# One gathered column of eight replaced by one-hot matmuls in layer 2 of a graph network

## What was changed

The first seven columns of a chunk are gathered as before. For the eighth, the whole table (3125 rows as 125 partitions x 25 rows x 128 values) is loaded into SBUF once. Per chunk, TensorE spreads the 128 source numbers over the partitions, VectorE compares them with the 25 node numbers of each partition (125 x 3200 comparisons, the tile HOT), TensorE adds up 25 matmuls of HOT with the table in PSUM, and ScalarE copies the 128 x 128 result into G. The comparison runs two chunks ahead; HOT has one buffer. Beside this, two small copies into MSG go from VectorE to ScalarE, the scaling of the scores moves into the exponential, and the tile XI has one buffer instead of two.

```diff
+                self.gathered = C - 1 if layer == 2 else C
...
-                        self.XI = [self.wide(f"XI{b}", 64) for b in range(2)]
+                        self.XI = [self.wide("XI", 64)] * 2
...
-                        wait(act, self.expanded, t - 1)
+                        wait(act, self.expanded, t)
...
-                    for c in range(C):
+                    for c in range(self.gathered):
...
                 if self.layer == 2:
-                    wait(v, self.exps_ready, t + 1)
+                    wait(v, self.sent, t * 2 + 2)
...
-                    st.do(nc.vector.tensor_copy(self.MSG[:, FE:R, 1:1 + C], self.EX[b][:, 1, :, :]))
+                    if self.layer == 0:
+                        st.do(nc.vector.tensor_copy(self.MSG[:, FE:R, 1:1 + C], self.EX[b][:, 1, :, :]))
...
-                st.do(nc.vector.tensor_copy(self.MSG[:, :, 0:1], SC[1 - b][:, 0:R, C:C + 1]))
+                if self.layer != 2:
+                    st.do(nc.vector.tensor_copy(self.MSG[:, :, 0:1], SC[1 - b][:, 0:R, C:C + 1]))
...
             def factors(self, act, t, n, b, first):
+                if self.layer == 2:
+                    wait(act, self.scanned, t)
+                    nc.scalar.activation(self.MSG[:, :, 0:1], SC[1 - b][:, 0:R, C:C + 1], ACT.Copy)\
+                      .then_inc(self.sent, 1)
...
-                    nc.scalar.activation(self.EX[b][:, 1, :, :], self.ARG[:, 1, :, :], ACT.Exp)\
+                    nc.scalar.activation(self.EX[b][:, 1, :, :], self.ARG[:, 1, :, :], ACT.Exp, scale=1.0 / D ** 0.5)\
                       .then_inc(self.exps_ready, 1)
+                    wait(act, self.exps_ready, t + 1)
+                    nc.scalar.activation(self.MSG[:, FE:R, 1:1 + C], self.EX[b][:, 1, :, :], ACT.Copy)\
+                      .then_inc(self.sent, 1)
...
+                            if first:
+                                sp.dma_start(KV[N, :, :], kv_tab[0:NODES, :].rearrange("(p k) f -> p k f", k=K))\
+                                  .then_inc(kv_in, 16)
...
+                    @block.tensor
+                    def _(pe):
+                        wait(pe, cast, 2)
+                        wait(pe, kv_in, 16)
+
+                        def spread_sources(t):
+                            wait(pe, hot, t)
+                            nc.tensor.matmul(SPREAD[:, 0:P], SRC_F[:, t:t + 1].to_broadcast([P, P]), IDENT[:, :],
+                                             start=True, stop=True).then_inc(src_spread, 1)
+
+                        spread_sources(0)
+
+                        def step(t, n, b, first, last):
+                            wait(pe, hot, t + 1)
+                            if not last:
+                                spread_sources(t + 1)
+                            wait(pe, placed, t)
+                            for k in range(K):
+                                ins = nc.tensor.matmul(PICK[:, 0:128], HOT[N, k, :], KV[N, k, :], start=(k == 0),
+                                                       stop=(k == K - 1))
+                            ins.then_inc(picked, 1)
+                        all_chunks(step)
...
+                        def place(t, b):
+                            wait(act, picked, t + 1)
+                            wait(act, e.scanned, t - 1)
+                            nc.scalar.activation(e.G[0][b][:, C - 1, :], PICK[:, 0:128], ACT.Copy).then_inc(placed, 1)
+
                         def step(t, n, b, first, last):
                             if first:
                                 e.turn(act, t, n, b, True)
+                                place(0, 0)
                             e.factors(act, t, n, b, first)
                             if not last:
                                 e.turn(act, t + 1, n + b, 1 - b, False)
+                                place(t + 1, 1 - b)
                             e.store_rows(act, t, n, b, first)
...
+                        def compare(t):
+                            wait(v, src_spread, t + 1)
+                            wait(v, picked, t)
+                            nc.vector.tensor_tensor(HOT[N, :, :], SPREAD[N, 0:P].unsqueeze(1).to_broadcast([NP, K, P]),
+                                                    NODE_F[N, :].unsqueeze(2).to_broadcast([NP, K, P]), ALU.is_equal)\
+                              .then_inc(hot, 1)
+
+                        compare(0)
...
                         def scores(t, n, b, first):
...
+                            wait(v, placed, t + 1)
...
-                            st.then(nc.vector.tensor_scalar(e.LG[:, :, 0:C], e.LG[:, :, 0:C], 1.0 / D ** 0.5, -5.0,
-                                                            ALU.mult, ALU.max))
...
-                            nc.vector.tensor_scalar(e.ARG[:, 1, :, :], e.LG[:, :, 0:C], 5.0, None, ALU.min)\
-                              .then_inc(e.args_ready, 1)
+                            nc.vector.tensor_scalar(e.ARG[:, 1, :, :], e.LG[:, :, 0:C], -5.0 * D ** 0.5, 5.0 * D ** 0.5,
+                                                    ALU.max, ALU.min).then_inc(e.args_ready, 1)
 
                         def step(t, n, b, first, last):
                             e.expand(v, t, n, b, first)
+                            if first:
+                                compare(1)
                             scores(t, n, b, first)
                             e.sums(v, t, n, b, first, e.G[0][b][:, :, 64:128])
+                            if not isinstance(t, int) or t + 2 < NCH:
+                                compare(t + 2)
```

More of the change, by code:

```diff
@@ L667, in __init__ @@
                 self.max_carried = self.sem("max_carried")
+                if layer == 2:
+                    self.sent = self.sem("sent")
                 self.copied_out, self.weighted = self.sem("copied_out"), self.sem("weighted")
@@ L786, in load_indices @@
                     for g in range(len(self.tables)):
-                        wait(sp, self.rows_in[g][b], n * (16 * C))
+                        wait(sp, self.rows_in[g][b], n * (16 * self.gathered))
                 for name, source in self.indices.items():
@@ L814, in sums @@
                 H, FE, R = self.H, self.FE, self.R
-                st = Steps(v, self.b_steps, t * (2 + (self.weights and self.layer > 0)))
+                st = Steps(v, self.b_steps, t * (1 if self.layer == 2 else 2))
                 wait(v, self.decays_ready, (t + 1) * self.n_decays())
                 if self.layer == 2:
-                    wait(v, self.exps_ready, t + 1)
+                    wait(v, self.sent, t * 2 + 2)
                 if weight is None:
@@ L1132, in edges_2 @@
                 e = Edges(ctx, 2, [(kv_tab, 128, "src")], {"src": src_ap})
+                N = slice(0, NP)
+                SRC = sb("SRC", [P, J], I32, ctx)
+                SRC_F = sb("SRC_F", [P, NCH], F32, ctx)
+                NODE, NODE_F = sb("NODE", [P, K], I32, ctx), sb("NODE_F", [P, K], F32, ctx)
+                KV = sb("KV", [P, K, 128], F32, ctx)
+                HOT = sb("HOT", [P, K, P], F32, ctx)
+                SPREAD, PICK = e.bank("SPREAD"), e.bank("PICK")
+                src_in, kv_in, numbered, cast = e.sem("src_in"), e.sem("kv_in"), e.sem("numbered"), e.sem("cast")
+                src_spread, hot, picked, placed = e.sem("src_spread"), e.sem("hot"), e.sem("picked"), e.sem("placed")
                 with nc.Block() as block:
@@ L1135, in _ @@
                     def _(sp):
+                        sp.dma_start(SRC[:, :], src_ap).then_inc(src_in, 16)
                         def step(t, n, b, first, last):
@@ L1142, in _ @@
                     def _(pool):
+                        nc.gpsimd.iota(NODE[:, :], [[1, K]], base=0, channel_multiplier=K).then_inc(numbered, 1)
                         e.first_rows(pool, q2_tab)
                         e.gathers(pool)
+                    @block.tensor
[17 more added lines that the diff above has]
+                        all_chunks(step)
                     @block.scalar
@@ L1162, in _ @@
                         e.constants(nc.vector)
-                        wait(v, e.ready, e.N_READY)
+                        wait(v, numbered, 1)
+                        nc.vector.tensor_copy(NODE_F[:, :], NODE[:, :]).then_inc(cast, 1)
+                        wait(v, src_in, 16)
+                        nc.vector.tensor_copy(SRC_F[:, :], SRC[:, :].rearrange("p (t c) -> p t c", c=C)[:, :, C - 1])\
+                          .then_inc(cast, 1)
+                        wait(v, cast, 2)
+                        wait(v, e.ready, e.N_READY)
+                        def compare(t):
[5 more added lines that the diff above has]
+                        compare(0)
                         def scores(t, n, b, first):
-                            st = Steps(v, e.a_steps, t * 3)
-                            wait(v, e.rows_in[0][b], (n + 1) * (16 * C))
+                            st = Steps(v, e.a_steps, t * 2)
+                            wait(v, e.rows_in[0][b], (n + 1) * (16 * e.gathered))
```

(1 more changed line is left out.)

## The program it belongs to

```python
q = (feats @ Wq + bq).reshape(n, H, D)
k = (feats @ Wk + bk).reshape(n, H, D)
v = (feats @ Wv + bv).reshape(n, H, D)
score = jnp.sum(k[src] * q[dst], axis=-1)
score = jnp.exp(jnp.clip(score / SCALE, -5.0, 5.0))      # SCALE = sqrt(64), H = 4, D = 16
wv = jax.ops.segment_sum(v[src] * score[..., None], dst, num_segments=n)
z = jax.ops.segment_sum(score, dst, num_segments=n)
wv = wv / (z[..., None] + 1.0)
```

## Where the time went without the edit

| | |
|---|---|
| median of the runs | 5992.06 us |
| the profiled execution, its own time | 6000.94 us |
| its span in the profile | 5999.1 us |
| VectorE (DVE) busy | 3557.7 us, 59% |
| GpSimd (POOL) busy | 3788.6 us, 63% |
| TensorE (PE) busy | 2708.1 us, 45% |
| ScalarE (ACT) busy | 1956.5 us, 33% |

### Profiler output for the unedited kernel

How to read it: one execution, slowest core, us unless ns; L and a number is a source line. 1 busy time by engine, 2 the same in 40 slices (tenths; PEclk the granted TensorE clock), 3 DMA queues, 4 the chain that set the end, 5 groups by cost and what they waited for, 6 DMA issues and landing times. The chain is left out here.

```text
span 5999.1 us, 49069 instructions
## 1 busy us (share of the span) xinstructions
PE 2708.1 (45%) x12353; PEld 2188.3 (36%) x12353; DVE 3557.7 (59%) x5306; ACT 1956.5 (33%) x3175; POOL 3788.6 (63%) x3569
## 2 busy tenths in 40 slices
PE   1555555555389999999999520000000610000001
PEld 0333333333278888888888420000000410000000
DVE  4655666666479999999999645555555532222223
ACT  0544554554224444444344212222222311111111
POOL 5555555555377777777777266666666057777774
PEclk8877788788689999999999655555555855555555
DMA  7555655565278888888888333333332632121111
GB/s 277 194 190 187 200 196 187 197 198 186 91 295 317 314 313 316 308 314 317 315 313 313 87 88 95 97 94 97 97 99 81 271 122 54 48 50 48 49 49 38
DMA packets 393537, 1064.66 MB, mean 177 GB/s; under 512 B 140390, under 2 KB 163490, under 8 KB 352228
## 3 DMA queue, kind: packets, MB, share of 16 engines
q1 hardware_dynamic: 229156, 753.21, 33.8%
q0 software_dynamic: 107840, 167.64, 11.1%
q10 hardware_dynamic: 56448, 142.93, 7.0%
HBM read 671.77 MB, written 391.75 MB: 177 GB/s over the span
## 5 line engine op out<-in xcount | busy, mean ns | idle before, releaser
L1361 PE MATMUL COLS<-CF,XF 128*128 128x256 f32 x6272 | 1485.3, 379 | 5.6 <-DVE XF L1469 5.6
L1361 PEld LDWEIGHTS COLS<-CF,XF 128*128 128x128 f32 x6272 | 1134.6, 190 | 129.8 <-DVE XF L1469 6.0
L777 POOL DMA_INDIRECT G<-xl_tab,IDX_src x784 | 758.9, 968 | 613.9 <-issue 386.6
L893 ACT ACTIVATE OUT<-SC 128x576 f32<-128x576 f32 (+3 forms) x392 | 573.3, 1462 | 1494.7 <-issue 803.1
L777 POOL DMA_INDIRECT G<-rel_tab,IDX_rel x784 | 800.0, 1020 | 411.4 <-issue 271.3
L1688 PE MATMUL CP<-IDENT,LROW 128*68 128x128 f32 (+1 forms) x12 | 3.4, 422 | 2236.5 <-DVE SM L1809 1142.7
L777 POOL DMA_INDIRECT G<-kv_tab,IDX_src x784 | 739.6, 943 | 357.0 <-issue 286.9
L1328 POOL DMA_INDIRECT G<-x_tab,SRC x784 | 758.7, 968 | 236.7 <-issue 217.0
L1688 PEld LDWEIGHTS CP<-IDENT,LROW 128*68 128x68 f32 (+1 forms) x12 | 1.5, 158 | 2237.6 <-DVE SM L1809 1143.5
L830 DVE TENSOR_TENSOR MSG<-G,EW 128x512 f32<-128x512 f32 x98 | 100.0, 1020 | 816.3 <-DMA G<-rel_tab,IDX_rel 807.2
L1000 PE MATMUL WK<-B2R,ONER 128*128 128x512 f32 x392 | 250.4, 639 | 600.6 <-ACT WKV L1051 493.2
(11 more groups left out here) (262 smaller groups left out, 5717.7 us busy)
## 6 DMA issues: line engine op xcount, KB each, us to landing
SHB<-ea9t SPq DMA_DIRECT2D x196, 1024.0 KB
wkv_tab<-WKV SPq DMA_DIRECT2D x98, 1024.0 KB
WKV<-wkv_tab SPq DMA_DIRECT2D x98, 1024.0 KB
scan<-OUT ACTq DMA_DIRECT2D x196, 288.0 KB
scan<-OUT ACTq DMA_DIRECT2D x98, 576.0 KB
rel_tab<-YS SPq DMA_DIRECT2D x25, 2048.0 KB
RAW<-spread SPq DMA_DIRECT2D x196, 256.0 KB
spread_q<-ZQ SPq DMA_DIRECT2D x98, 512.0 KB
```

The source lines that it names most:

```text
L777: pool.indirect_dma_start(out=self.G[g][b][:, c, :], out_offset=None, in_=tab, in_offset=bass.IndirectOffsetOnAxis(ap=self.IDX[which][b][: ...
L893: nc.scalar.activation(self.OUT[b][:, :, 0:WD], SC[b][:, 0:WD, 1:1 + C].rearrange("p r j -> p j r"), ACT.Copy).then_inc(self.copied_out, 1)
L1361: nc.tensor.matmul(acc, XF[b][:, k, edges_], CF[:, k, :], start=(k == 0), stop=False)
```

## Expected

VectorE was taken to become the limit: 9.0 us busy plus 1.5 us of handovers, 10.5 against 11.3 us per chunk. With 0.3 us charged for late starts, 98 x 0.5 - 5 = about 45 us less: 5947 us, range 5900 to 6085.

## On the chip

The kernel now needs 1.6% more time.

The changed kernel takes 6080.30 us (median of 8 runs, 6068.17 to 6132.99) against 5991.45 us of the kernel before (10 runs): 1.0157 times the time, 95% interval 1.0133 to 1.0182, or 89 us more.

What follows compares the result with a forecast made beforehand.

Steps and rivals of the forecast that it cites:

- 25 small matmuls of about 5.5 us: TensorE's picking per chunk in layer 2: about 5.5 us, hidden behind the 7 us VectorE needs between two comparisons.
- the sum itself: VectorE per chunk in layer 2: 6.1 - 0.6 + 3.5 = 9.0 us busy, plus about 1.5 us of handovers, 10.5 us.
- The comparison at 3.5 us: Added VectorE operation over 3200 elements per chunk, priced at about 3.5 us from a 4096-element one of 4.415 us.
- GpSimd paces the kernel before: Layer 2 before: eight gathers cost about 10 us of each 11.3 us chunk, plus about 1.5 us waiting at its boundary.
- GpSimd stops being the limit: Layer 2: one gather fewer saves 1.25 us, GpSimd needs about 8.7 us per chunk plus its boundary; VectorE becomes the limit.
- Three small operations off VectorE: Layer 2, per chunk: three operations of at most 0.27 us each leave VectorE, about 0.6 us in all.
- Late starts of VectorE: Layer 2: VectorE instructions start up to 1.9 us late with no releaser shown; 0.3 us per chunk charged.
- the strongest way to a slower kernel: Late starts stay and all fall on VectorE: some 2 us, 12.4 us per chunk, about 6100 us; chance of slower 0.39.
- 5 us for loading the table: Layer 2: a single charge of 5 us for loading the table.

## Review

### Why the prediction was wrong

The main cause of the slow-down is a wait that the change brings in: one buffer of one-hot values, written by the comparison on VectorE (3.49 us) and read by the picking on TensorE (25 matmuls per chunk, 7.65 us on average), with a matmul that spreads the source numbers over the partitions between them. The three follow one another (11.95 us with their handovers), and a chunk takes 11.92 us where it took 11.22 us before: 68 us in 97 chunks. A second buffer, with the gathers left out of both kernels, took the wait away and 193.7 us with it (6150.55 to 5956.85 us). With the gathers in place the second buffer brought half of the chunks to 9.94 us, but in the others TensorE reported the picking done 8.5 us late on average, and the kernel took 6113.22 us. The other 21 us of the 89 are the start of the layer, which waits for the table that the picking reads.

- *The failed step: 25 small matmuls of about 5.5 us, hidden behind the 7 us that VectorE needs between two comparisons.* They took 7.1 to 8.5 us, and with the spreading ahead of them 8.2 us on average, while VectorE's work between two comparisons took 6.5 us. The price was read from a row in which four operations had taken 1.04 us, in proportion 6.5 us for 25 and 5.5 us only by the 0.21 us between their starts; those were transposes, with one TensorE instruction each. A float32 matmul is two instructions: 4900 records for 98 x 25. The trace of the kernel before has such matmuls right behind that row, four of them in eight records:

```profile
4647.24 1.94 PE L1719 MATMUL PO<-W,AT 64*125 64x64 f32 x8 [0.68 <-ACT AT L1750]
```

At the 1.2 GHz of these rows 50 records would take 10.7 us; the granted clock of 0.78 (mean over the layer) brought it down to 7.65 us. Only at 2.4 GHz throughout would they take 5.6 us, and the loop about 9.9 us, an estimate from the spacing of the records. The Trainium skill says in "FP8 and Floating Point Precision", Matmul Precision, TensorE Precision Notes, that true FP32 takes 4 passes through the array; as an estimate from that page, with each pass taken as one clock per column, 25 x 4 x 128 columns at 1.2 GHz are 10.7 us, and the spacing of the records at 1.2 GHz, 0.213 us, agrees.

- *With that, the sum itself, 9.0 us busy and 1.5 us of handovers, 10.5 us per chunk.* It has no term for the comparison's wait for the picking, which was taken to be hidden. Of VectorE's work alone it was close: 9.1 us busy per chunk (894.5 us in 98), and 9.99 us per chunk with the wait taken away (two buffers, no gathers).
- *The comparison at 3.5 us*: 3.492 us. Right.
- *GpSimd paces the kernel before, with about 1.5 us per chunk of waiting at its boundary*: right only in part. The 11.22 us per chunk are a mean of two kinds: 57 chunks take 10.04 us on average, about the 10 us of eight gathers, and 40 chunks 12.91 us. Those are the chunks with late starts of VectorE, in which its instructions start up to 1.9 us after all that the profile shows them to wait for. As an estimate, 97 x (11.22 - 10.04) = some 115 us of the time before lay in the late starts. The changed kernel has none of them, and is slower all the same.
- *GpSimd stops being the limit*: right. With no gather at all the kernel took 1.0151 times the time before, with seven 1.0157. From scan to scan it is 11.92 us with and without them. So the gathers that were left cost nothing by then. The eighth one, put back beside the picking, did add 156 us, but 137 us of that were late reports of TensorE (below), and the median chunk stayed at 12.0 us.
- *Three small operations off VectorE, 0.6 us*: alone, with eight gathers and no picking, they changed nothing (0.9999 times before, 0.9988 to 1.0009). There 43 chunks without late starts took 9.84 us, still the pace of eight gathers, and 54 with late starts 12.17 us.
- *Late starts of VectorE, 0.3 us per chunk left, 2 us in the strongest way to a slower kernel*: there are none in the changed kernel, where no register or semaphore instruction of VectorE takes over 0.5 us (from 3510 to 4550 us; 300 do in the kernel before). The time came out near that of the strongest way (6100 us), but not by it: that is luck.
- *5 us for loading the table*: the start of the layer grew by 21 us, as the first comparison can't come before the table is there: TensorE's program waits for it even ahead of the first spreading of source numbers.

### What to carry to other kernels

Work moved to an idle engine is hidden only if the buffer between the two engines lets them overlap. With one buffer, writer and reader take turns, and the reader has to fit into what the writer's engine does besides: 6.5 us here, where the reader and the matmul ahead of it took 8.2 us. The engines' busy shares don't show this. Before a price is taken from a row, count its records against the operations in the program: a transpose and a float32 matmul differ by a factor of two here. A mean per chunk can be that of two kinds of chunk with different limits, so look at the single chunks before the mean is put down to one engine. And a second buffer that is right by the sum (9.94 us per chunk) can still lose, so it has to be timed.

### What the runs showed that was not expected

TensorE's semaphore updates can come long after the record of the matmul that carries them: up to 12.7 us with two one-hot buffers and seven gathers (6113.22 us), where 47 of 98 chunks have over 1 us, and up to 13.2 us with half of the picking (6005.74 us). They came in three kernels with gathers, in no chunk of the changed kernel's trace, which has gathers too, and in neither kernel without gathers, which ran on another chip. The Trainium skill says in "Perfetto Trace Analysis", Tensor Engine Instruction, that the end of a TensorE instruction in the profile is estimated and not observed; the late updates here fit that, and they alone show when a result was usable. What holds them back is open: it was seen only with gathers, but a gather under way doesn't always do it, and with two one-hot buffers the granted clock fell at no fixed distance ahead of the release (1.2 to 10.5 us).

VectorE's late starts in the kernel before may be of the same kind, which no run shows. In such a stretch of its trace VectorE's register and semaphore instructions took about 0.70 us each, some 1.40 us, against 0.02 to 0.06 us otherwise, and its own semaphore updates came up to 0.8 us after the end of the instruction. They are in both kernels in which TensorE is idle in this layer (the kernel before, and the one with the small moves alone) and not in the changed one. Why they come was not tried.
